# A fused adaLN block on eight cores: where in the MLP phase the next two tiles' normalised inputs are prepared

## What was changed

The two prep_tile calls for the next group move from after the fc2 bias matmuls into the loop over m, behind the fc2 step of m = 24. prep_tile itself, the evictions and all waits stay as they are. As each engine's stream is in order, the preparation now stands between slices 24 and 25 in the streams of TensorE, ScalarE, VectorE and SyncE alike.

```diff
                 inc=SGE.bump())
             if m >= 1:
                 emit_fc2(g, m - 1)
+            if m == 24 and g + 1 < 8:
+                prep_tile(2 * g + 2, (g + 1) % 2, 0)
+                prep_tile(2 * g + 3, (g + 1) % 2, 1)
         emit_fc2(g, 31)
...
-        if g + 1 < 8:
-            prep_tile(2 * g + 2, (g + 1) % 2, 0)
-            prep_tile(2 * g + 3, (g + 1) % 2, 1)
         for lt, t in enumerate(tiles):
             ob = obA if lt == 0 else obB
             E.wait("vector", SF2T, SF2T.n)
```

## The program it belongs to

```python
x = x + (attn_out @ proj_w.T + proj_b)
y = _layernorm(x, ln2_w, ln2_b)
y = jax.nn.gelu(y @ fc1_w.T + fc1_b, approximate=False)
x = x + (y @ fc2_w.T + fc2_b)
return x
...
x = x + ga * _L0_attn_ref(h, ...)
```

## Baseline

| what | value |
|---|---|
| time, median of 3 runs | 2892.53 us (2892.08 to 2901.35) |
| the profiled execution | 2891.73 us, span of the slowest core 2890.1 us |
| PE busy / DVE busy / ACT busy | 61% / 28% / 27% of the span |
| L1214 fc1 matmul, x2048 | 287.3 us busy; 101.6 us idle until DVE L1127 (8 times), 56.7 us until DVE L1253 (7 times) |
| L1193 fc2 matmul, x1024 | 273.3 us busy |
| L1174 transposes, x128 | 52.6 us idle until DVE L1168 (16 times) |
| L1156 ScalarE pass of the preparation | median 1239 ns |

### Profiler output for the unedited kernel

The page is one execution under the profiler, slowest core; times in us unless marked ns, Lnnn a source line. Parts: engine busy times, 40 slices in busy tenths (PEclk is TensorE's granted clock), DMA queues, the critical chain, the costliest instruction groups (busy, mean ns, idle before and its releaser), DMA issues.

```text
span 2890.1 us, 32310 instructions; the slowest of 8 cores (2879.2 to 2890.1 us)
## 1 busy us (share of the span) xinstructions
PE 1767.2 (61%) x10437; PEld 929.4 (32%) x10437; DVE 812.1 (28%) x1708; ACT 778.5 (27%) x1694; POOL 70.5 (2%) x132
## 2 busy tenths in 40 slices
PE   0320345535776776674346888888711179999999
PEld 0100111212334444442224555555400024444443
DVE  2214332232114444433222111111133311111111
ACT  0012222222234444441002222222233322222222
POOL 0000000000000000000110000000011100000000
PEclk9855677767866566565667888988855589999999
DMA  8243111111233223222663111110066511111110
GB/s 264 88 124 102 59 48 62 59 59 66 87 111 103 95 88 103 81 67 96 198 190 106 44 45 44 44 37 30 30 215 213 198 41 37 37 37 37 37 37 33
DMA packets 109425, 249.37 MB, mean 86 GB/s; under 512 B 30505, under 2 KB 44977, under 8 KB 107214
## 3 DMA queue, kind: packets, MB, share of 16 engines
q1 hardware_dynamic: 71088, 153.42, 17.3%
q10 hardware_dynamic: 27938, 60.33, 5.4%
q0 software_dynamic: 10240, 33.56, 3.6%
HBM read 186.95 MB, written 60.32 MB: 86 GB/s over the span
## 4 chain that ended last, share of the span: by engine, by line
PE 52%; DVE 16%; DMA 14%; ACT 8%; issue 7%; ACTq 1%; DVEq 1%; SPq 0%; PEldq 0%; POOL 0%; PEld 0%; POOLq 0%
PE bank L1660 8%; PE bank L1214 7%; PE bank L1193 7%; PE bank L1674 6%; DMA arena<-wfc2T 5%; PE bank L658 4%; PE bank L952 3%; PE bank L895 3%; DMA arena<-wmod 3%; PE bank L808 3%; PE bank L692 2%; DMA arena<-w_in 2%; DMA arena<-wqkvT 2%; PE bank L1643 1%; PE bank L920 1%
## 5 line engine op out<-in xcount | busy, mean ns | idle before, releaser
L1214 PE MATMUL bank<-arena 128*128 128x256 bf16 x2048 | 287.3, 288 | 158.3 <-DVE arena L1127 101.6
L1214 PEld LDWEIGHTS bank<-arena 128*128 128x128 bf16 x2048 | 210.1, 103 | 249.2 <-issue 169.7
L1193 PE MATMUL bank<-arena 128*128 128x512 bf16 x1024 | 273.3, 392 | 0.3 <-ACT arena L1222 0.3
L1674 PE MATMUL bank<-arena 128*128 128x512 bf16 x1024 | 244.0, 381 | 3.5 <-DMA arena<-s_h2T 3.5
L628 PE MATMUL bank<-ident_bf,arena 128*128 128x128 bf16 x144 | 18.2, 306 | 364.0 <-DVE arena L622 364.0
L1660 PE MATMUL bank<-arena 128*128 128x512 bf16 x1024 | 239.3, 379 | 0.0
L1222 ACT ACTIVATE arena<-bank,arena 128x256 bf16<-128x256 f32 x256 | 121.2, 473 | 426.8 <-PE bank L1214 426.8
L952 PE MATMUL bank<-arena 64*128 64x128 bf16 x768 | 116.3, 291 | 107.7 <-ACT arena L965 90.0
L1683 ACT ACTIVATE arena<-bank 128x512 f32<-128x512 f32 x128 | 76.4, 597 | 378.7 <-PE bank L1677 264.9
L1687 DVE TENSOR_SCALAR arena<-arena 128x512 bf16<-128x512 f32 x128 | 62.2, 486 | 375.8 <-ACT arena L1683 375.8
L965 ACT ACTIVATE arena<-bank 128x384 bf16<-128x384 f32 x256 | 124.7, 488 | 148.8 <-PE bank L952 106.0
(11 more groups left out here) (183 smaller groups left out, 2169.5 us busy)
## 6 DMA issues: line engine op xcount, KB each, us to landing
arena<-wmod SPq DMA_DIRECT2D x16, 1536.0 KB, 8.4
arena<-x_ext SPq DMA_DIRECT2D x34, 512.0 KB, 5.2
arena<-wfc2T POOLq DMA_DIRECT2D x64, 256.0 KB, 4.4
arena<-wfc1T SPq DMA_DIRECT2D x64, 256.0 KB, 4.2
arena<-w_in POOLq DMA_DIRECT2D x64, 256.0 KB, 4.0
arena<-s_s SPq DMA_DIRECT2D x32, 512.0 KB, 5.1
arena<-w_in SPq DMA_DIRECT2D x64, 256.0 KB, 4.9
arena<-wqkvT SPq DMA_DIRECT2D x24, 512.0 KB, 4.5
```

Of the source, the lines that this page charges most:

```text
L1193: st=tT_r[mu % 2]: e.matmul(bf(b)[:, :], st[:, l * 128:(l + 1) * 128], wfc2_bf[:, mm * 1024 + nn * 512: mm * 1024 + nn * 512 + 512], start ...
L1214: e.matmul(bf(b)[:, 0:256], wfc1_bf[:, kk * DFF + mm * 128: kk * DFF + mm * 128 + 128], zt[:, kk * 256:(kk + 1) * 256], start=(kk == 0), s ...
L1674: e.matmul(bf(b)[:, :], ht[:, ts(kk, 128)], w1_bf[:, (ee * 8 + kk) * 512:(ee * 8 + kk) * 512 + 512], start=(kk == 0), stop=False))
```

## Timing with the edit

Run time went up by 1.0%.

| | before | after |
|---|---|---|
| time, median of 8 runs | 2893.36 us | 2924.09 us |
| ratio | 1 | 1.0101, 95% interval 1.009 to 1.0113 |
| the profiled execution | 2891.73 us | 2921.52 us |
| spans of the eight cores, mean | 2885.0 us | 2913.5 us |
| PE / DVE / ACT busy | 61 / 28 / 27% | 61 / 28 / 27% |

The change made the kernel 1.0% slower, and 2924.1 us is 0.9 us from the 2925 that was predicted. "Pitch" is the time from one group's first fc1 matmul behind the eviction to the next group's; six pitches lie between the first group and the last.

The account below looks back on a forecast made before the run. The prediction took TensorE to set the MLP's pace inside a group and a serial VectorE and ScalarE chain between groups; 8 us chains, 16 us clock and 10 us first group made 34 us more, 2925 us, range 2909 to 2936.

Parts of the forecast that it names:

- The length of the chains: TensorE's waits per group: 9.1 us in mid-loop plus 7.4 us of eviction against 15.25 us, 8 us more over six groups.
- The clock: Two gaps of over 7 us per group each lower TensorE's clock: six more losses of 2.7 us, 16 us.
- The first group: At m = 24 TensorE waits for VectorE's preparation behind all weight casts: 1570 against 1560, 10 us more.
- The other side: Shorter gaps keep the clock up, slices 25 to 31 absorb part: about 2889 us; chances 0.04 faster, 0.06 within 0.3%.

## Review

### Why the prediction was right

The main cause, shown: the move put TensorE's transposes into the middle of its in-order stream, directly behind the ScalarE and VectorE passes they wait for, so the passes run beside next to no matmul there either. TensorE stood 3.87 and 3.58 us before the two tiles' transposes while the matmuls of slice 25 needed nothing of them. With the passes at slices 24 and 27 and the transposes two slices later, same instructions, the kernel took 2856.7 us, 67 us less than the changed one and 1.3% below the kernel before.

- The length of the chains. Forecast: 9.1 us in the loop and 7.4 us of eviction against 15.25 us before, 1.3 us more in a group, 8 us in all. Measured in the second group of one core: 9.3 and 7.55 us, 1.6 us more, so 9 to 10 us for six groups; in the others the gap in the loop is 9.1 to 9.3 us on every core and the other 7.55. The chain was right, a little too short, mostly because the first tile's transposes now also ran at the half clock (1.01 us against 0.61).
- The clock. Forecast: a second fall of the granted clock per group, 2.7 us each, 16 us in all. It does fall, to 0.50, in either gap. The step was right and its term too large. In the second group of one core, the slow start behind each shorter gap costs 2.2 to 2.3 us (two fc1 steps and one fc2 step, a step being the eight fc1 or the four fc2 matmuls of a slice, took 4.78 and 4.88 us, where 0.87 us each make 2.6), while that behind the old long gap cost 2.7 in the group that the forecast read. Over all groups of the six cores without missing records the means are 2.1 and 2.1 us against 2.4. The net is 1.7 to 1.8 us a group either way, near 11 us in all; the forecast had read the cost at one of the dearer gaps, and let it stand for the shorter gaps too. With TensorE kept busy by unused matmuls through the waits, and the chain untouched, the clock stayed at 1.00 and the pitch fell from 77.80 to 74.95 us, 0.5 us above the 74.46 of the kernel before. So most of what a group grew by hangs on the second fall (2.1 us of it slow matmuls and 0.8 us slow transposes inside the chain).
- The first group. Forecast: 10 us, because VectorE's preparation stands behind all weight casts and TensorE waits for it with slices 25 to 31 undone. Measured in the mean of the cores: from the last cast's end to the next group 23.2 us before, 31.75 with the change, and 23.2 again with that group alone put back, so 8.5 us. The whole group rose by only 6.5 us between the two traces, because the last cast came 156.2 us after the first fc1 matmul before and 154.1 with the change; what sets that was not looked into.
- The other side. The forecast's strongest way to end not slower, that shorter gaps keep the clock up and slices 25 to 31 absorb the chain, did not come about: the clock fell in both gaps, and as the transposes stand ahead of slice 25 in TensorE's stream, its first matmul started only at 1621.74, behind the second tile's (1620.94).

The mean spans of the two traces add up: six times 3.34 us, or 20.0, and 6.5 for the first group; the phase began 1.6 us later, the last group was 0.4 us shorter, and what follows the phase took 0.8 us more. That is the 28.5 us by which the mean span of the cores grew. The forecast's 34 us, against a measured 30.7 between the medians, owes its closeness to its mechanisms. That it missed the time by only 0.9 us is luck: 34 us added to 2892.5 was rounded down to 2925, the kernel before came out 0.8 us higher in eight runs than in three, and the clock term was some 5 us too large and that of the first group 1.5, where the chains were a little too short.

The Trainium skill, TensorE: Matmul & The Clock Gate, Step-by-step: what each phase is for, says that TensorE runs its matmuls in program order and draws only weight loads forward. The trace agrees: no matmul of slice 25 started in the 9.3 us. The same page, What's actually happening, has the array at half clock by default and freed by its own activity, which is what the run with the filled waits shows (1.00 instead of 0.50). The Trainium skill, Perfetto Trace Analysis, Optimization Strategy, advises to make the dependencies behind a gap start sooner. Here that alone cost 1.0%, and it paid only once other matmuls stood between the start and the wait.

### What to carry to other kernels

Moving a chain of other engines' work earlier hides it only if the instruction that waits for it stays later: on every in-order stream, put matmuls between the start of the passes and the transposes that need them, as long as the pass chain (4.2 us here, from the ScalarE pass to the transposes; two slices of 1.74 us left 0.40 us of waiting). Check the middle engine as well: with both tiles' passes behind one another, ScalarE waited 2.88 us for VectorE with a GELU behind it, and 21 us of the gain were lost, with the clock's falls that followed. Splitting one long gap of TensorE in two can cost the clock's fall twice, and where weights are still being cast during the first pass of a loop, work placed behind the casts holds up that pass.

### What the runs showed of the hardware

Not expected: what the slow start costs is not set by the length of the gap alone. In the kernel before every gap was 15.2 to 15.4 us long, and the loss behind it ran from 1.3 to 2.9 us over the six cores without missing records. At the restart that the forecast read it was 2.7; on core 0 below, where two fc1 steps took 3.06 us instead of 1.74 and all behind them ran at full speed, it was 1.3:

```profile
1855.33 3.23 PE L1214 MATMUL bank<-arena 128*128 128x256 bf16 x16 [8.08 <-DVE arena L1253]
1858.39 1.03 PE L1193 MATMUL bank<-arena 128*128 128x512 bf16 x4
```

Behind the gaps of 7.55 us it ran from 1.4 to 2.3, in the mean 2.1 against 2.4; whether a shorter gap costs less by its length is not shown.

And the granted clock could fall to 0.50 where TensorE had stood only 2.91 us for the late GELU, and it fell after the wait: it was still 1.00 while TensorE stood and fell about a microsecond after the matmuls had resumed, and the eight fc1 matmuls behind it took 1.55 us instead of 0.87. The same wait did not always do it. Over the later groups of the eight cores of that trace the clock fell behind 28 of these waits, stayed at 1.00 behind 17, and was low already at 3; what decides it these runs do not show. Two waits of 0.40 us a group left it at 1.00 in all groups.
